# Decoder layer with eight experts: 71 expert tiles in place of 72

### Which function is being tuned?

```python
xt = x.reshape(bs * slen, dim)                  # 4096 tokens of 256
scores = softmax(xt @ gate_w.T)
top_scores, sel = top_k(scores, 2)              # 8192 routed rows
routed_in = xt[token_idx] * top_scores_sorted[:, None]
for e in range(8):
    m = (eid == e)[:, None]
    xe = where(m, routed_in, 0.0)
    h = silu(xe @ w1[e]) * (xe @ w3[e])
    out_routed = out_routed + where(m, h @ w2[e], 0.0)
out = (silu(xt @ w1s[0]) * (xt @ w3s[0])) @ w2s[0]
out = out.at[token_idx].add(out_routed)
```

### Which lines change?

The count of expert tiles is 71, (2 x 4096 + 8 x 127) // 128, where it was 2 x 32 + 8 = 72. Experts with c_e rows need the sum of ceil(c_e / 128) tiles, which this bounds. The loops went by pairs of tiles; each now has a single tile behind its pairs, which uses slot 0. The number of TensorE's rounds, (count - 5) // 4, is 16 with either count. The tables of the tiles are one entry shorter.

```diff
--- before.py
+++ after.py
@@ -59,7 +59,8 @@
     IDLE_ROW = E * REGION
     ROW = D + 1
     RESULTS = B * T * TOP_K
-    EXPERT_TILES = TOP_K * NT + E
+    EXPERT_TILES = (TOP_K * B * T + E * (P - 1)) // P
+    assert EXPERT_TILES % 2 == 1
 
     rows_in = nc.dram_tensor("rows_in", (IDLE_ROW + P, ROW), F32, kind="Internal").ap()
     rows_out = nc.dram_tensor("rows_out", (RESULTS, D), F32, kind="Internal").ap()
@@ -428,9 +429,10 @@
             with sp.Fori(1, EXPERT_TILES // 2) as m:
                 load_tile(2 * m, 0)
                 load_tile(2 * m + 1, 1)
-
-            sp.wait_ge(ey_out[0], 8 * EXPERT_TILES)
-            sp.wait_ge(ey_out[1], 8 * EXPERT_TILES)
+            load_tile(EXPERT_TILES - 1, 0)
+
+            sp.wait_ge(ey_out[0], 8 * (EXPERT_TILES + 1))
+            sp.wait_ge(ey_out[1], 8 * (EXPERT_TILES - 1))
             def load_got(b, k):
                 after(sp, fin_s, b - GOT + 1)
                 sp.dma_start(got[:, k], got_v[bass.ds(b, 1)].squeeze(0)).then_inc(got_in[k], 16)
@@ -687,10 +689,11 @@
                 n = 2 * m
                 tile_step(n, 0)
                 tile_step(n + 1, 1)
-            tile_step(EXPERT_TILES - 4, 0)
-            tile_step(EXPERT_TILES - 3, 1, ahead3=False)
-            tile_step(EXPERT_TILES - 2, 0, ahead3=False, ahead2=False)
-            tile_step(EXPERT_TILES - 1, 1, ahead3=False, ahead2=False)
+            tile_step(EXPERT_TILES - 5, 0)
+            tile_step(EXPERT_TILES - 4, 1)
+            tile_step(EXPERT_TILES - 3, 0, ahead3=False)
+            tile_step(EXPERT_TILES - 2, 1, ahead3=False, ahead2=False)
+            tile_step(EXPERT_TILES - 1, 0, ahead3=False, ahead2=False)
 
 
             with act.Fori(0, B) as b:
@@ -871,6 +874,7 @@
             with pool.Fori(1, EXPERT_TILES // 2) as m:
                 store_tile(2 * m, 0)
                 store_tile(2 * m + 1, 1)
+            store_tile(EXPERT_TILES - 1, 0)
 
 
 
@@ -1263,7 +1267,7 @@
                               e_down=digits // E ** (ROUND + k) % E)
             for n in range(2 + ROUND * ROUNDS, EXPERT_TILES):
                 tile_step(n, n % 2, ahead3=n + 3 < EXPERT_TILES, ahead2=n + 2 < EXPERT_TILES)
-            tile_down(EXPERT_TILES - 1, 1, tile_expert(EXPERT_TILES - 1))
+            tile_down(EXPERT_TILES - 1, 0, tile_expert(EXPERT_TILES - 1))
 
 
 
@@ -1667,11 +1671,12 @@
             with dve.Fori(1, EXPERT_TILES // 2 - 2) as m:
                 tile_step(2 * m, 0)
                 tile_step(2 * m + 1, 1)
-            tile_step(EXPERT_TILES - 4, 0)
-            tile_step(EXPERT_TILES - 3, 1, ahead3=False)
-            tile_step(EXPERT_TILES - 2, 0, ahead3=False, ahead2=False)
-            tile_step(EXPERT_TILES - 1, 1, ahead3=False, ahead2=False)
-            tile_copy_y(EXPERT_TILES - 1, 1)
+            tile_step(EXPERT_TILES - 5, 0)
+            tile_step(EXPERT_TILES - 4, 1)
+            tile_step(EXPERT_TILES - 3, 0, ahead3=False)
+            tile_step(EXPERT_TILES - 2, 1, ahead3=False, ahead2=False)
+            tile_step(EXPERT_TILES - 1, 0, ahead3=False, ahead2=False)
+            tile_copy_y(EXPERT_TILES - 1, 0)
 
 
             def add_got(b, k):
```

### What does the profiler show before the change?

One profiled execution on the slowest core, in us unless ns is written; L12 is line 12 of the kernel. 1 busy time (PEld: TensorE's weight loads), 2 busy tenths in 40 slices (PEclk: granted clock), 3 DMA queues, 4 the chain that ended last, 5 costly groups with the idle time before them and its releaser, 6 DMA issues.

```text
span 797.4 us, 19181 instructions
## 1 busy us (share of the span) xinstructions
PE 697.0 (87%) x5538; PEld 585.0 (73%) x5539; DVE 536.5 (67%) x1468; ACT 361.7 (45%) x832; POOL 317.8 (40%) x474
## 2 busy tenths in 40 slices
PE   3767999999999999999999998962999999999800
PEld 2555888888888888888888887752788888888600
DVE  1533777777777777777777866537767677777546
ACT  2356475555555556556556555321343434343200
POOL 3242235435435434534544544233144444444400
PEclk9678999999999999999999999877899999999955
DMA  9700001101101101101100100355223333333189
GB/s 301 251 2 21 21 1 47 47 0 46 46 0 46 46 6 40 46 7 39 46 7 27 35 14 15 133 181 148 68 95 95 93 99 98 99 96 99 44 287 344
DMA packets 44527, 62.51 MB, mean 78 GB/s; under 512 B 5285, under 2 KB 31663, under 8 KB 44496
## 3 DMA queue, kind: packets, MB, share of 16 engines
q1 hardware_dynamic: 32544, 40.03, 16.0%
q0 software_dynamic: 6576, 16.95, 6.1%
q10 hardware_dynamic: 5376, 5.12, 2.0%
HBM read 39.90 MB, written 23.24 MB: 79 GB/s over the span
## 4 chain that ended last, share of the span: by engine, by line
PE 83%; DVE 6%; DMA 5%; ACT 3%; issue 2%; SPq 1%; POOL 1%; DVEq 0%; POOLq 0%; ACTq 0%
PE bank L899 14%; PE bank L1207 12%; PE bank L890 8%; PE score_banks L1207 7%; PE score_banks L883 4%; PE score_banks L1015 4%; PE score_banks L1042 3%; DMA w_raw<-rows_out 3%; PE bank L917 3%; PE bank L960 3%; PE bank L907 3%; PE bank L883 2%; PE bank L1215 2%; PE score_banks L1230 2%; PE bank L1090 2%
## 5 line engine op out<-in xcount | busy, mean ns | idle before, releaser
L864 POOL DMA_INDIRECT rows_out<-ek,dest_i x72 | 70.8, 983 | 114.1 <-DVE ek L1642 91.4
L1365 DVE TENSOR_REDUCE mx<-score_banks 128x16 f32<-128x1920 f32 x32 | 69.0, 2155 | 19.9 <-PE score_banks L1015 19.9
L806 POOL DMA_INDIRECT rows_in<-xs,pos_cur x64 | 64.6, 1010 | 41.3 <-issue 19.6
L770 POOL TENSOR_SCALAR kg<-kg 128x512 f32<-128x512 f32 x16 | 30.0, 1875 | 123.5 <-DVE kg L1306 123.5
L545 ACT ACTIVATE p_full<-score_banks 120x1024 f32<-120x1024 f32 x64 | 62.0, 1021 | 35.1 <-PE score_banks L1042 33.8
L664 ACT ACTIVATE th<-bank 128x256 f32<-128x256 f32 x72 | 27.7, 385 | 105.1 <-PE bank L1207 105.1
L1632 DVE SCALAR_TENSOR_TENSOR gate<-th,bank 128x256 f32<-128x256 f32 x72 | 30.3, 421 | 43.4 <-ACT th L664 43.4
L1207 PE MATMUL bank<-w_hi,xe_hi 128*128 x144 | 58.0, 403 | 0.7 <-DVE xe_lo L1620 0.7
L899 PE MATMUL bank<-xn_hi,self_hi 128*128 128x256 f32 x180 | 57.5, 319 | 0.0
L1207 PE MATMUL bank<-w_hi,xe_lo 128*128 x144 | 57.2, 397 | 0.0
L1207 PE MATMUL bank<-w_lo,xe_hi 128*128 x144 | 57.2, 397 | 0.0
(11 more groups left out here) (220 smaller groups left out, 2119.4 us busy)
## 6 DMA issues: line engine op xcount, KB each, us to landing
xe<-rows_in SPq DMA_DIRECT2D x72, 128.5 KB
w_raw<-rows_out SPq DMA_DIRECT2D x16, 512.0 KB, 6.1
x_all<-in_x SPq DMA_DIRECT2D x16, 256.0 KB, 3.1
w_sb<-in_w SPq DMA_DIRECT2D x1, 4096.0 KB, 18.8
w_raw<-in_w SPq DMA_DIRECT2D x2, 2048.0 KB, 11.1
out<-x_all ACTq DMA_DIRECT2D x16, 256.0 KB, 6.2
w_sb<-in_w SPq DMA_DIRECT2D x1, 2048.0 KB, 23.1
ctx_sb<-in_ctx_mem SPq DMA_DIRECT2D x16, 120.0 KB
```

What stands on the lines that cost most here:

```text
L806: g.indirect_dma_start(out=rows_in[:], out_offset=bass.IndirectOffsetOnAxis(ap=pos_cur[:, j, k:k + 1], axis=0), in_=xs[:, j, k, :], in_off ...
L864: g.indirect_dma_start(out=rows_out[:], out_offset=bass.IndirectOffsetOnAxis(ap=dest_i[:, s:s + 1], axis=0), in_=ey[:, s, :], in_offset=No ...
L1365: dve.tensor_reduce(mx[:, :, :, 2 * c:2 * c + 2].rearrange("p j r e -> p r j e"), SC[:, :, 0:2 * TT * S].rearrange("p r (j e s) -> p r j e ...
```

### How long did it take before?

| what | value |
|---|---|
| time, median of 3 | 797.03 us (790.99 to 797.92) |
| the profiled execution's own time | 799.16 us |
| its span | 797.4 us |
| mean granted TensorE clock | 0.936 |
| PE busy | 697.0 us, 87% of the span |
| DVE busy | 536.5 us, 67% |
| ACT busy | 361.7 us, 45% |
| POOL busy | 317.8 us, 40% |
| chain that ended last: PE, DVE, DMA, ACT | 83%, 6%, 5%, 3% |

### What was predicted before the run?

The prediction took TensorE to bound the expert-tile loop; 797.0 us less 2.8 us for one single step gave 794.2 us, 0.35% down, between 790.0 and 797.5 us, with 0.92 for a change within 1%.

### Faster or slower?

Run time went down by 0.52%.

| | before (72 tiles) | after (71 tiles) |
|---|---|---|
| median | 797.14 us (790.99 to 799.74, 19 executions) | 791.4 us (787.98 to 796.77, 18 executions) |
| profiled execution, its span | 799.16 us, 797.4 us | 794.80 us, 792.7 us |
| mean granted TensorE clock | 0.936 | 0.935 |
| PE busy | 697.0 us | 692.0 us |

The ratio is 0.9948, with a 95% interval of 0.9923 to 0.9973: 4.1 us less by the ratio (0.0052 x 797), 5.7 us less by the medians. One more execution of the 71 tiles, 844.93 us at a mean clock of 0.812, is left out as a slow one.

A forecast was written before the change was run, and what follows sets the result against it.

The forecast's parts named there:

- TensorE bounds the loop: Loop over expert tiles: TensorE's matmuls fill 39.96 of 40 us, 16 matmuls and 2.63 us a tile.
- The step that goes: End of the expert-tile loop: one of six single TensorE steps behind the 16 four-tile rounds goes, 2.76 to 2.90 us.
- The drain: Last stores up to the readback of rows_out: as long as before, two stores beginning 4.1 us apart, begun one step earlier.
- The odd count and the longer unrolled tail: Behind the loops' pairs: the last tile using slot 0 and one more unrolled step on two engines should cost nothing.
- The strongest case against: Kernel's end: last store waits 2.06 us more, a fetch costs some 2 us; about 799 us with a slow execution.
- The spread between executions: Whole kernel: three earlier times lie 7 us apart, more than twice the gain, so this mostly sets the range.

### Why the prediction held, and what it didn't see

**The main cause.** One tile less saves one step of TensorE, which paces the loop over the expert tiles: about 2.8 us. From the first up-product to the end of the execution the kernel takes 237.8 us with 72 tiles, 235.0 and 235.5 us with 71 in two traces, 232.2 us with 70 and 228.3 us with 68. Among executions with a high mean clock (0.943 or more) 71 tiles come out 2.85 us ahead in the median, and among those with a low one (0.936 or less) 2.95; the few between them, 5 against 15, lie 4.8 us apart. The forecast was 2.8 us less, 794.2 us, between 790.0 and 797.5; measured were 791.4 us at first (797.14 before) and 796.47 us in a second comparison (796.98 before).

**TensorE bounds the loop, at 2.63 us a tile: held.** After the change it is busy 39.95 of 40 us in the middle of the loop. With five of six matmuls of both products left out for four idle tiles, an estimated 7.0 us of matmuls, the kernel took only 2.1 us less: TensorE sets the pace, but the stores of GpSimd, 2.05 us apart for idle tiles, stand just behind it. A cheaper product in those tiles meets the stores at once; a missing tile takes its store along.

**The step that goes is a single one behind the rounds, 2.76 to 2.90 us: held to 0.3 us.** First to last up-product fell from 190.6 to 187.6 and 187.5 us, which is 3.0 and 3.1. With 70 tiles it was 185.1 us, so two single steps are worth 5.5 us, 2.75 each. Four tiles that go as one round are worth 10.2 us there, 2.55 each, so a single step is the dearer kind. That 71 tiles save no more than 2.8 and 2.3 us to the end of the execution, as the traces have it, is because the part behind the last up-product took 47.4 and 48.0 us where it took 47.2. The prediction put nothing down for that; why it grew is not shown, and with 70 tiles it was 47.1.

**The drain stays as long, begun one step earlier: held.** From the last up-product's start to the readback's it was 10.9 us and is 10.8. That it is part of the path was shown by leaving out the store of the last idle tile alone: the readback began 2.17 us sooner than in a trace of 72 tiles with the same start. The last stores, of idle tiles, move next to no bytes and take 2.06 to 2.10 us. The Trainium skill, DMA: Bandwidth & Descriptors, Anatomy of one DMA, gives a DMA issued from GpSimd a fixed cost of about 2.0 us, whatever its size, most of it for the completion. The traces agree with the size; they don't show what the time goes to.

**The odd count and the longer unrolled tail cost nothing: held.** 72 tiles with one turn of the loops less and its two tiles written out behind them took 1.0003 (0.9973 to 1.0033) of the time before, and 237.7 us from the first up-product to the end. The odd count was tried by going on to 70 tiles: two tiles less saved 5.6 us, 2.8 each, and one less saved 2.8 us in one trace and 2.3 in the other, so an odd count costs 0.5 us at most. The strongest case against, an odd drain with one store more in its way and a late fetch, about 4 us in all, didn't occur.

**The spread between executions: taken for noise, and that was the weak place.** The prediction's sum had only one term, 2.8 us. The first comparison's 4.1 us by the ratio (2.2 to 6.1) holds it, but its middle is not one tile, and the 5.7 us between the medians less so: that the number came out within the range is owed to the range's width as well. The executions of either kernel reach the loop at different times. In the traces whose clock was 0.82 to 0.85 between 20 and 30 us and 0.50 between 30 and 40, the first expert tile came at 559.3 to 559.8 us; in those with 1.00 and 0.77 to 0.98, at 552.2 or 552.3 us; with 0.91 and 0.50, at 557.7 us. That last one is the first trace of the 71 tiles, and its early arrival is 1.9 of the 4.7 us between the two traced spans. The same kernel, taken again, arrived late and led by 0.5 us in the median, with a ratio of 0.9988 (0.9955 to 1.002). In the first comparison 9 of 18 executions of the 71 tiles had a mean clock of 0.943 or more, in the second 2 of 12.

The start is not the whole of it. Of the 7.3 us between a late and an early trace of 72 tiles, 3.8 were there at 50 us and 3.7 at a group of matmuls in the last batch row's cross attention; 2.8 more came within the 8 us from that group on, where the late one's clock was at 0.50 and the early one's at 1.00, and 0.8 between there and the loop.

In the first batch row the same 24 matmuls took from 7.14 to 8.40 us on the chain. The Trainium skill, TensorE: Matmul & The Clock Gate, Part 1, What's actually happening, says that the number and the length of a kernel's cold matmuls vary between executions of one kernel, with the phase of the activity monitor at its start, and puts the penalty of that ramp under 1% of a typical span. The traces agree that it varies in code that the change doesn't touch, by 1.26 us of some 797, 0.16%; the 7.6 us by which the arrival at the loop moves are 0.95%, but they hold the later falls of the clock as well.

**What stays open.** Why the clock falls in some executions and not in others, in the first batch row and in the last, and whether the greater share of early arrivals in the first comparison was chance, wasn't tried; no run changed the first 40 us. That the shares are chance is argued, from two comparisons of one kernel that differ; it isn't shown.

### What carries over to other kernels?

When a change takes away one step of the engine that paces a loop, read the step from the stretch in which it falls (the rolled rounds gave 2.55 us a tile, the single steps behind them 2.75), and check that the drain behind the loop keeps its form. When the gain is smaller than the spread between executions, don't compare whole times alone: set a mark at the first instruction of the loop in each trace and compare from there. Sort the executions by their mean clock before taking medians, and give every group, also the one that doesn't fit. A kernel whose executions fall in two heaps can seem to gain twice its due in one comparison and nothing in the next.

### What did the runs show of the hardware?

- The clock that TensorE finds after a wait decides how long the next matmuls are. The same eight matmuls of the first batch row took 2.93 us in the kernel before and 1.57 in the one with 70 tiles. Here is TensorE's timeline of the latter, then of the former (start us, us, engine line, operation):

```profile
27.16 1.57 PE L960 MATMUL bank<-spare,kg 128*128 128x256 f32 x8 [3.42 <-DVE kg L1318]
```

```profile
27.69 2.93 PE L960 MATMUL bank<-spare,kg 128*128 128x256 f32 x8 [3.42 <-DVE kg L1318]
```

  In both TensorE had been busy from 14 us on and then stood idle for 3.42 us before the eight, waiting for VectorE's kg. In the kernel before the granted clock was at 0.50 by 27 us, its lower level, 1.2 GHz; with 70 tiles it was still at 1.00, 2.4 GHz, and fell between 35 and 36 us.
- The clock column doesn't show the slow first matmuls. In the kernel before, a matmul of the first 24 lasts 631 ns on the mean between 15 and 19 us and 379 ns between 21 and 22 us, and the column reads 1.00 in both.
- An indirect store whose rows all lie out of bounds is not free: it is 2.06 to 2.10 us on the chain. The three of the kernel before in its last 7 us ahead of the readback are 144 packets, and the bytes moved in that stretch round to 0.00 MB. Two stores that carry 128 rows each are 2.43 and 3.92 us of the chain near the end of the kernel with 68 tiles.
